# Two attention layers on one core: value weights loaded first and copied by ScalarE, batch 0's value product ahead of f and g, eight fillers for ten, and a new order on every engine

## The chip, the cores and the metric

One core of a Trainium2 chip runs the kernel. The metric is the device time of one execution in microseconds; lower is better. A core has five engines that run beside each other, each working off its own list of instructions in order: TensorE (PE; its weight loads are shown as PEld), VectorE (DVE), ScalarE (ACT), GpSimd (POOL) and SyncE (SP, which here only starts transfers). They wait for each other by semaphores. TensorE writes its results to PSUM, which has eight banks.

## The reference

Four batches of 128 channels x 256 positions go through two layers.

```
# layer 0, per batch x [C=128, S=256]
norm = (x - mean) / sqrt(var + 1e-5)              # over the 256 positions
F, G, H = f_w @ norm + f_b, g_w @ norm + g_b, h_w @ x + h_b
att  = softmax(F.T @ G, axis=-1)                  # 256 x 256
x1   = o_w @ (H @ att.T) + o_b + x
# layer 1: 8 heads of 16 channels; emb is a fixed 64 x 256 table
qk   = concat(x1, emb).T                          # 256 x 192
q, k, v = qk @ Wq, qk @ Wk, x1.T @ Wv
o    = softmax(q k.T / 4) v                       # per head
y    = (o @ Wout + bout).T + x1
```

## The kernel before, in words

The lists of all engines are written out by hand: each engine's block (SP, POOL, ACT, DVE, PE) defines small steps and then calls them in the order in which that engine does them. What a step waits for is a semaphore that another engine's step raises. PSUM banks are given by tables of numbers at the top (F_BANK, SCORE, MAX_T and so on); `take` on TensorE waits, before a bank is written, for the step that last reads its old contents.

**Layer 0.** SP loads x batch by batch; ACT's queue loads the weights: `wf` in two pieces (first f, g and the five bias columns, then h and o), then the embedding weights `we` and the second layer's `ws`. While nothing is there, TensorE multiplies ten tiles of zeros, the fillers (`keep_warm`). h and o are multiplied into one matrix w_ho on TensorE (`value_weights`, L835), copied out of PSUM on VectorE (L522). VectorE makes the statistics of a batch (`norm_stats`), POOL the reciprocal root, VectorE the normalised batch xn (`normalise`, L516). TensorE then makes f and g (`f_and_g`, L789, L791), whose biases are added by ACT or DVE on the way out of PSUM. `energy` (L800) multiplies them, the maxima are taken on DVE (`tile_max`, `first_max`), the exponentials on ACT (`tile_exp`, `first_exp`), the reciprocals of the sums on DVE, and the scaling (`scale_tile`) on whichever of ACT, DVE and POOL has it in its list. `attention_T` (L816) transposes the result on TensorE, `values` (L782) makes x times w_ho for two batches at a time, and `first_out` (L827) multiplies both. `residual` on DVE (L562) adds bias and x: this is x1.

**Layer 1.** q and k of a batch come from `project` (L869), for batch 0 from `embed_first` and `project_first` (L853, L861); the part of the embedding is made once (`embed_once`, L844) and copied out. q and k are cut into three bf16 parts each (part 0, 1, 2: round, subtract, round, subtract), and transfers put six pairs of parts under each other into `stack` (`stack_block`, L199; for batch 0 in two halves by heads, `side` 0 and 1, so twelve transfers; for the others six). So a score is one bf16 matmul over 96 rows. The transfers are started by SP, ACT and POOL as their lists say; POOL's own have a semaphore of their own (POOL_STACKS). `scores(n)`, n = 0 to 31 (L892), makes two heads of one half batch; `second_max` on DVE (L583) takes the maxima. After eight heads' halves `max_parts` on POOL cuts the maxima into two bf16 parts, `transposed_max` on TensorE turns them, `maxT_copy` copies them out, and `shift` on SP puts them into the stack as two further rows. `scores_T` (L922) then makes the transposed scores with the maxima taken off, `second_exp` on ACT (L424) the exponentials, `attend` (L958) the product with v, which carries a column of ones for the sums. DVE turns the result in blocks (`turn`), POOL divides by the sums, DVE turns back, `second_out` (L991) multiplies with Wout. The second half of batch 3 is done in two halves by positions (`last_exp`, `half_attend` L971, `half_turn` L618, `half_norm`, `half_turn_back` L644, `half_out` L997, `half_finish` L657), so that the end is short.

Of the kernel before, what the change touches and what calls it, by code (L numbers as in the profile page):

```python
# [23 lines left out]
B, C, S = 4, 128, 256  # L24
# [17 lines left out]
WARM = 10  # L42
RAW_OUT = (0, 1, 2)
F_BANK, G_BANK = (1, 4, 2, 1), (2, 1, 4, 0)
ENERGY, ENERGY_SECOND = (0, 6, 2, 6), 2
ATT_T, ATT_T_SECOND, VAL = (5, 5, 3, 4), 7, (1, 2)
FIRST, VALUE = (0, 5, 4, 1), (7, 4, 7, 6)
WEIGHT_BANK, EMB_BANKS, QK_FIRST, QK = 7, (7, 3), (6, 1), (1, 5, 5, 2)
SCORE = (4, 1, 2, 0, 0, 6, 4, 3, 0, 6, 1, 7, 6, 1, 3, 2, 3, 1, 2, 3, 1, 3, 2, 1, 2, 1, 2, 1, 0, 2, 1, 0)
SCORE_T = (2, 4, 4, 6, 4, 6, 4, 6, 4, 6, 4, 6, 4, 0, 3, 6)  # L50
MAX_T = (5, 5, 7, 4, 5, 0, 5, 1)
OUT, LAST_OUT = (6, 0, 3), (5, 4)
AV = ((0, 0), (3, 3), (2, 2), (5, 0))
AV_LAST = (2, 1)
POOL_STACKS = ((0, 5, 1), (1, 5, 0), (2, 2, 0), (2, 4, 0), (3, 1, 0))


def attention_layers(nc, x, w_first, w_second, w_emb, const, const16, ones, out):
    ctx = ExitStack()
    with ctx:  # L60
# [14 lines left out]
        f_wT, g_wT, h_w, o_wT = (wf[:, i:i + C] for i in (0, C, 2 * C + BIASES, 3 * C + BIASES))  # L75
# [141 lines left out]
        def val_copy(eng, copy, two):  # L217
            eng.wait_ge(val_done, two + 1)
            copy(v_first[:, 2 * two:2 * two + 2, :, :].rearrange("p b t c -> p (b t c)"),
                         bank(VAL[two])).then_inc(val_ready[two], 1)  # L220
# [54 lines left out]
        def _(sp):  # L275
# [20 lines left out]

            stack_block(sp, 0, 0, 0)
            stack_block(sp, 0, 5, 0)
            stack_block(sp, 0, 3, 1)
            stack_block(sp, 0, 1, 0)  # L300
            stack_block(sp, 0, 2, 1)
            stack_block(sp, 0, 4, 1)
            stack_block(sp, 0, 0, 1)
# [12 lines left out]
            stack_block(sp, 3, 2)  # L316
            shift(3)
            stack_block(sp, 3, 5)
# [11 lines left out]
        def _(pool):  # L330
# [24 lines left out]

            scale_tile(1, 1)
            part1_of_first(pool, pool.tensor_copy, 0)
            scale_tile(2, 1)
            first_rest(pool, 1)
            pool_stack(0, 5, 1)  # L360
            last_part(pool, 1)
            scale_tile(3, 1)
            pool_stack(1, 5)
# [8 lines left out]
            pool_stack(3, 1)  # L372
            last_part(pool, 3)
            max_parts(pool, 3)
            max_parts(pool, 4)
# [388 lines left out]
        def _(pe):  # L764
# [404 lines left out]
```

## Time and profile before

| | us |
|---|---|
| median of 3 runs (60.75 to 61.43) | 61.07 |
| the profiled execution | 61.3 |
| its span | 59.5 |
| PE busy, 432 instructions | 53.7 (90%) |
| PEld busy | 36.1 (61%) |
| DVE busy, 112 instructions | 45.9 (77%) |
| ACT busy, 66 instructions | 34.3 (58%) |
| POOL busy, 45 instructions | 23.8 (40%) |

The span runs from the first instruction of the program to the last; what the execution's own time has beyond it lies around the program. A busy TensorE need not be TensorE at its peak, because matmuls are pipelined and their ends are modelled. In the chain that ended last TensorE holds 72% of the span, DMA 11%, VectorE 6%. An fp32 matmul shows as two instructions, so four products of 128 columns are x8 in a row of the trace.

### The profile page before, as it was taken

The numbers are of one execution on the slowest core, as the hardware profiler recorded it, in microseconds if no ns is written. First come the engines' busy times: TensorE is split into PE (matmuls) and PEld (weight loads), VectorE is DVE, ScalarE is ACT, GpSimd is POOL, SyncE is SP. The second block draws the span as 40 slices with busy tenths as digits, with TensorE's granted clock in tenths as the row PEclk, the third lists the DMA queues.
The fourth block names the chain that finished last, engine by engine and source line by source line (L and its number), as shares of the span: only waits on it lengthen the run. The fifth ranks groups of instructions, "written<-read, shape, count | busy, mean of one in ns | idle before, by whom it ended". The sixth has DMA issues, their size and how long they took to land.

```text
span 59.5 us, 1260 instructions
## 1 busy us (share of the span) xinstructions
PE 53.7 (90%) x432; PEld 36.1 (61%) x432; DVE 45.9 (77%) x112; ACT 34.3 (58%) x66; POOL 23.8 (40%) x45
## 2 busy tenths in 40 slices
PE   3997999999999999879999999996999999999620
PEld 1336688767768988558855784843573556456300
DVE  0066798998998689998999989994888768468740
ACT  0810564830335778374289986769594995998300
POOL 6107030072201699995789870202002040373520
PEclk9999999999999999999999999999999999999997
DMA  0698700000036443595381366530000000002033
GB/s 0 167 338 302 242 12 0 0 0 0 0 113 175 129 108 113 118 264 146 90 216 55 94 173 145 133 85 6 0 3 0 3 11 3 0 0 79 31 125 119
DMA packets 7463, 5.35 MB, mean 90 GB/s; under 512 B 850, under 2 KB 7058, under 8 KB 7458
## 3 DMA queue, kind: packets, MB, share of 16 engines
q1 hardware_dynamic: 5266, 3.12, 18.8%
q10 hardware_dynamic: 1968, 1.58, 8.6%
q0 software_dynamic: 224, 0.59, 3.5%
q8 instruction: 3, 0.05, 0.4%
q14 instruction: 2, 0.02, 0.1%
HBM read 1.58 MB, written 0.52 MB: 35 GB/s over the span
## 4 chain that ended last, share of the span: by engine, by line
PE 72%; DMA 11%; DVE 6%; ACT 2%; issue 2%; SPq 1%; DVEq 0%
PE psum L892 11%; PE psum L922 9%; PE psum L958 9%; DMA stack<-qk_part 6%; PE psum L827 6%; PE psum L800 6%; PE psum L869 5%; DMA x_sb<-x 5%; PE psum L789 4%; PE psum L878 3%; PE psum L816 3%; PE psum L782 3%; PE psum L791 3%; PE psum L903 2%; PE psum L991 2%
## 5 line engine op out<-in xcount | busy, mean ns | idle before, releaser
L583 DVE TENSOR_REDUCE neg_max<-psum 128x2 f32<-128x512 f32 x32 | 20.4, 684 | 2.8 <-PE psum L892 2.6
L424 ACT ACTIVATE probs<-psum 128x1024 f32<-128x1024 f32 x14 | 14.2, 1019 | 1.8 <-PE psum L922 1.3
L892 PE MATMUL psum<-stack 96*128 96x256 bf16 x64 | 10.7, 274 | 0.9 <-DMA stack<-qk_part 0.5
L922 PE MATMUL psum<-stack 98*128 98x256 bf16 x64 | 9.3, 273 | 0.0
L958 PE MATMUL psum<-probs,v_sb 128*32 128x256 f32 x112 | 8.2, 386 | 0.0
L892 PEld LDWEIGHTS psum<-stack 96*128 96x128 bf16 x64 | 5.4, 97 | 4.4 <-DVE neg_max L583 1.2
L922 PEld LDWEIGHTS psum<-stack 98*128 98x128 bf16 x64 | 5.8, 97 | 2.6 <-issue 1.9
L337 POOL TENSOR_TENSOR rstd<-var_eps,neg_half 128x1 f32<-128x1 f32 x4 | 2.3, 587 | 8.7 <-DVE var_eps L512 8.7
L270 POOL CAST max_part<-neg_max 128x8 bf16<-128x8 f32 x7 | 1.4, 197 | 8.7 <-DVE neg_max L583 8.6
L983 PE MATMUL psum<-warm 128*128 128x512 bf16 x10 | 3.8, 562 | 0.9 <-DVE warm L660 0.9
L341 POOL TENSOR_TENSOR o_norm_T<-o_T,sum_rec 128x256 f32<-128x256 f32 x3 | 1.9, 644 | 5.9 <-DVE sum_rec L594 5.9
L827 PE MATMUL psum<-att_T,v_first 128*128 128x256 f32 x16 | 4.3, 390 | 0.0
L354 POOL TENSOR_SCALAR att_n<-att,exp_rec 128x256 f32<-128x256 f32 x3 | 2.8, 924 | 3.5 <-DVE exp_rec L532 3.4
L262 ACT COPY max_T<-psum 8x256 bf16<-8x256 bf16 x7 | 2.5, 359 | 2.8 <-PE psum L903 2.8
L958 PEld LDWEIGHTS psum<-probs,v_sb 128*32 128x32 f32 x112 | 3.2, 108 | 1.6 <-issue 1.2
L800 PE MATMUL psum<-g_sb,f_sb 128*128 128x256 f32 x16 | 4.1, 380 | 0.0
L224 ACT COPY att_T<-psum 128x512 f32<-128x512 f32 x3 | 1.8, 586 | 3.9 <-PE psum L816 3.9
L209 POOL TENSOR_TENSOR qk_part<-qk_rest,qk_part 128x512 bf16<-128x512 f32 x3 | 3.6, 1188 | 0.8 <-ACT qk_part L248 0.7
L204 POOL TENSOR_TENSOR qk_rest<-qk,qk_part 128x512 f32<-128x512 f32 x3 | 3.5, 1154 | 0.9 <-ACT qk_part L244 0.8
L508 DVE BATCH_NORM_STATS2 stats<-x_sb 128x6 f32<-128x256 f32 x4 | 1.7, 421 | 2.6 <-DMA x_sb<-x 2.6
L404 ACT ACTIVATE att<-psum,neg_max 128x256 f32<-128x256 f32 x6 | 2.8, 474 | 1.5 <-DVE neg_max L527 1.5
L199 POOL DMA_DIRECT2D stack<-qk_part x5 | 3.3, 655 | 0.2 <-ACT qk_part L248 0.2
(93 smaller groups left out, 96.1 us busy)
## 6 DMA issues: line engine op xcount, KB each, us to landing
stack<-qk_part SPq DMA_DIRECT2D x11, 128.0 KB, 2.5
x_sb<-x SPq DMA_DIRECT2D x4, 128.0 KB, 3.6
stack<-qk_part POOLq DMA_DIRECT2D x4, 128.0 KB, 2.6
out<-out_sb SPq DMA_DIRECT2D x4, 128.0 KB, 1.7
stack<-qk_part SPq DMA_DIRECT2D x7, 64.0 KB, 2.1
ws<-w_second ACTq DMA_DIRECT2D x1, 384.0 KB, 5.8
stack<-qk_part ACTq DMA_DIRECT2D x3, 128.0 KB, 2.5
we<-w_emb ACTq DMA_DIRECT2D x1, 256.0 KB, 4.8
```

What stands on the lines that cost most here:

```text
L199: eng.dma_start(stack[blk:STACK:BLOCKS, b, heads, :, :], qk_part[rows, b, q_at:k_at + 1:k_at - q_at, :]).then_inc(done[b][side or 0], 16)
L204: eng.tensor_tensor(qk_rest[:, b, :, :], qk[:, b, :, :], part(b, 0), ALU.subtract).then_inc(rest_ready[b], 1)
L209: eng.tensor_tensor(part(b, 2), qk_rest[:, b, :, :], part(b, 1), ALU.subtract).then_inc(part2_ready[b], 1)
L424: act.activation(probs[:, b % 2, c // TILES, c % TILES, :, :].rearrange("p j s -> p (j s)"), bank(at, 2).rearrange("p k n -> p (k n)"), AC ...
L583: dve.tensor_reduce(neg_max2[:, b, t, h:h + 2], bank(SCORE[n]).rearrange("p (h s) -> p h s", h=2), axis=AX.X, op=ALU.max, negate=True).the ...
L800: last = pe.matmul(bank(at)[:, t * S:(t + 1) * S], f_sb[:, b, t * P:(t + 1) * P], g_sb[:, b, :], start=True, stop=True)
L827: last = pe.matmul(bank(FIRST[b])[:, 0:S], v_first[:, b, t, :], att_T[:, b, t, :], start=(t == 0), stop=(t == TILES - 1))
L869: last = pe.matmul(bank(QK[b])[:, i * S:(i + 1) * S], w, x1[:, b, :], start=True, stop=True)
L892: last = pe.matmul(bank(SCORE[n])[:, i * S:(i + 1) * S], q_stack[0:STACK, b, h + i, t * P:(t + 1) * P], k_stack[0:STACK, b, h + i, :], sta ...
L922: last = pe.matmul(bank(at + j // 2)[:, (j % 2) * S:(j % 2 + 1) * S], k_stack[0:STACK + SHIFT, b, head, t * P:(t + 1) * P], q_stack[0:STAC ...
L958: last = pe.matmul(bank(AV[b][g])[j * ROWS:(j + 1) * ROWS, g * S:(g + 1) * S], v_sb[:, b, t, PER * g + j, :, :].rearrange("p i d -> p (i d)"),
L983: pe.matmul(bank(where), warm[:].to_broadcast([P, P]), warm[:].to_broadcast([P, BANK]), start=True, stop=True)
```

## The change

The halves of `w_first` change places: h, o and the biases are loaded first, f and g second. ACT instead of DVE copies w_ho and makes its bias. Seven fillers stand at the start and one behind the value weights. `values` works on one batch at a time; batch 0's stands ahead of `f_and_g(0)`. `embed_once` stands right behind `energy(0)`. Both scalings of batch 1 are on POOL, and so is one more subtraction of batch 0 (`last_of_first`). The banks, the issuing engines of the stack blocks (POOL_STACKS has two half blocks of batch 0 and two blocks each of batches 2 and 3) and the order on each engine are new. The copies of the last maxima go from DVE to ACT, and `second_out(1)` stands behind the first `half_attend` pair.

```diff
-WARM = 10
+WARM, WARM_MORE = 7, 1
-POOL_STACKS = ((0, 5, 1), (1, 5, 0), (2, 2, 0), (2, 4, 0), (3, 1, 0))
+POOL_STACKS = ((0, 4, 0), (0, 0, 1), (2, 2, 0), (2, 4, 0), (3, 2, 0), (3, 0, 0))
-        f_wT, g_wT, h_w, o_wT = (wf[:, i:i + C] for i in (0, C, 2 * C + BIASES, 3 * C + BIASES))
+        f_wT, g_wT, h_w, o_wT = (wf[:, i:i + C] for i in (2 * C + BIASES, 3 * C + BIASES, 0, C))
...
             stack_block(sp, 1, 0)
             stack_block(sp, 1, 1)
-            stack_block(sp, 1, 4)
+            stack_block(sp, 1, 2)
             stack_block(sp, 1, 3)
-            stack_block(sp, 2, 0)
             shift(0)
             stack_block(sp, 2, 5)
             shift(1)
+            stack_block(sp, 3, 4)
             stack_block(sp, 3, 3)
             shift(2)
-            stack_block(sp, 3, 0)
-            stack_block(sp, 3, 4)
-            stack_block(sp, 3, 2)
+            stack_block(sp, 3, 5)
             shift(3)
-            stack_block(sp, 3, 5)
+            stack_block(sp, 3, 1)
...
+            def value_weights():
+                act.wait_ge(w_ho_done, 1)
+                act.copy(w_ho[:], bank(WEIGHT_BANK)[:, 0:C]).then_inc(w_ho_ready, 1)
+                act.activation(bias_ho[:], bank(WEIGHT_BANK)[:, C:C + 1], ACT.Identity, bias=o_b).then_inc(bias_ho_ready, 1)
+
-            act.dma_start(wf[:, 0:2 * C + BIASES], w_first[:, 0:2 * C + BIASES]).then_inc(fg_in, 16)
-            act.dma_start(wf[:, 2 * C + BIASES:], w_first[:, 2 * C + BIASES:]).then_inc(ho_in, 16)
+            act.dma_start(wf[:, 0:2 * C + BIASES], w_first[:, 0:2 * C + BIASES]).then_inc(ho_in, 16)
+            act.dma_start(wf[:, 2 * C + BIASES:], w_first[:, 2 * C + BIASES:]).then_inc(fg_in, 16)
...
-            act.wait_ge(fg_in, 16)
-            f_bias(0)
+            act.wait_ge(ho_in, 16)
+            value_weights()
             f_bias(1)
-            g_bias(1)
             tile_exp(0)
+            embed_copy(act, act.copy, 0)
             tile_exp(1)
+            scale_tile(0, 0)
             attT_tile(act, act.copy, 0)
             val_copy(act, act.copy, 0)
+            embed_copy(act, act.copy, 1)
             first_exp(1)
...
             second_exp(2, 2)
+            maxT_copy(act, act.copy, 7)
             second_exp(2, 3)
...
-            def values(two):
-                take(VAL[two], val_ready[two], 1)
-                if two == 0:
+            def values(b):
+                two, i = b // 2, b % 2
+                if i == 0:
+                    take(VAL[two], val_ready[two], 1)
+                if b == 0:
                     pe.wait_ge(w_ho_ready, 1)
...
             keep_warm(7, WARM)
-            pe.wait_ge(fg_in, 16)
             value_weights()
+            keep_warm(4, WARM_MORE)
+            values(0)
             f_and_g(0)
```

TensorE, from its first instruction to the transposes of batch 0 (L983/L989 are the fillers, L782/L787 the value products, L850 the embeddings):

```order
L983 MATMUL psum<-warm 128x512 x10
L835 MATMUL psum<-wf 128x128
L836 MATMUL psum<-wf 128x1
L789 MATMUL psum<-xn,wf 128x256
L791 MATMUL psum<-xn,wf 128x256
L789 MATMUL psum<-xn,wf 128x256
L791 MATMUL psum<-xn,wf 128x256
L800 MATMUL psum<-g_sb,f_sb 128x256 x2
L782 MATMUL psum<-w_ho,x_sb 128x128 x4
L800 MATMUL psum<-g_sb,f_sb 128x256 x2
L816 MATMUL psum<-ident,att_n 128x128 x4
```

The same stretch with the change:

```order
L989 MATMUL psum<-warm 128x512 x7
L841 MATMUL psum<-wf 128x128
L842 MATMUL psum<-wf 128x1
L989 MATMUL psum<-warm 128x512
L787 MATMUL psum<-w_ho,x_sb 128x128 x2
L796 MATMUL psum<-xn,wf 128x256
L798 MATMUL psum<-xn,wf 128x256
L796 MATMUL psum<-xn,wf 128x256
L798 MATMUL psum<-xn,wf 128x256
L807 MATMUL psum<-g_sb,f_sb 128x256 x2
L850 MATMUL psum<-we 128x256 x2
L787 MATMUL psum<-w_ho,x_sb 128x128 x2
```

Two of the four value products moved ahead of f and g; the other two stand behind the embeddings, and energy(1) follows them.

POOL, from the reciprocal roots to the first maxima (L354/L353 is a scaling, L204 and L209 subtractions of batch 1, L199 a stack block), before:

```order
L337 TENSOR_TENSOR rstd<-var_eps,neg_half 128x1 x4
L354 TENSOR_SCALAR att_n<-att,exp_rec 128x256
L258 CAST qk_part<-qk_rest 128x256
L354 TENSOR_SCALAR att_n<-att,exp_rec 128x256
L204 TENSOR_TENSOR qk_rest<-qk,qk_part 128x512
L199 DMA stack<-qk_part 16x4x512
L209 TENSOR_TENSOR qk_part<-qk_rest,qk_part 128x2x256
L354 TENSOR_SCALAR att_n<-att,exp_rec 128x256
L199 DMA stack<-qk_part 16x8x512
L270 CAST max_part<-neg_max 128x2x4
```

And with the change:

```order
L336 TENSOR_TENSOR rstd<-var_eps,neg_half 128x1 x4
L353 TENSOR_SCALAR att_n<-att,exp_rec 128x256 x2
L214 TENSOR_TENSOR qk_part<-qk_rest,qk_part 128x256
L199 DMA stack<-qk_part 16x8x256
L353 TENSOR_SCALAR att_n<-att,exp_rec 128x256
L199 DMA stack<-qk_part 16x8x256
L204 TENSOR_TENSOR qk_rest<-qk,qk_part 128x512
L209 TENSOR_TENSOR qk_part<-qk_rest,qk_part 128x2x256
L353 TENSOR_SCALAR att_n<-att,exp_rec 128x256
L270 CAST max_part<-neg_max 128x2x4
```

POOL now scales both halves of batch 1, makes a third part of batch 0 and starts two half blocks of batch 0 ahead of its work on batch 1.

## Rows read from the trace of the kernel before

**Rows 1.** Stretches: length, busy time (instructions) per engine, clock, DMA share, GB/s.

```profile
35.00:40.00 5.00, 4.89 (x62) 3.29 (x60) 4.91 (x9) 3.62 (x6) 0.79 (x4) 1.00 0.46 118
```

**Rows 2.** Timeline of PE, first 6 us: start, length, line, idle before.

```profile
0.91 3.84 PE L983 MATMUL psum<-warm 128*128 128x512 bf16 x10 [0.91 <-DVE warm L660]
4.59 0.38 PE L835 MATMUL psum<-wf 128*128 128x128 f32 x2
...
5.44 0.70 PE L789 MATMUL psum<-xn,wf 128*128 128x256 f32 x2 [0.35 <-DVE xn L516]
```

**Rows 3.** Timeline of PE, at 25 and at 41 us.

```profile
25.50 0.38 PE L892 MATMUL psum<-stack 96*128 96x256 bf16 x2 [0.39 <-issue]
...
41.33 0.61 PE L892 MATMUL psum<-stack 96*128 96x256 bf16 x4 [0.46 <-DMA stack<-qk_part]
```

**Rows 4.** Waits of the weight loads: us in total, times, longest.

```profile
PEld psum L869 <- DVE x L562: 0.7, 2, 0.5
```

**Rows 5.** Timeline of PE from 4.5 us: the last two fillers.

```profile
4.15 0.60 PE L983 MATMUL psum<-warm 128*128 128x512 bf16 x2
```

**Rows 6.** Timeline of ACT's queue at the start.

```profile
0.73 0.41 ACTq L436 DMA_DIRECT2D wf<-w_first  x1
```

**Rows 7.** Transfers of the first weights: issuing queue, KB, us to landing.

```profile
wf<-w_first ACTq DMA_DIRECT2D x1, 130.5 KB, 2.9
wf<-w_first ACTq DMA_DIRECT2D x1, 128.0 KB, 3.2
```

**Rows 8.** Timeline of ACT: a copy, an exponential of batch 1, one of batch 3.

```profile
10.58 0.37 ACT L229 COPY att_T<-psum 128x256 f32<-128x256 f32 x1 [1.01 <-PE psum L816]
...
11.32 0.49 ACT L404 ACTIVATE att<-psum,neg_max 128x256 f32<-128x256 f32 x1
...
49.88 1.02 ACT L424 ACTIVATE probs<-psum 128x1024 f32<-128x1024 f32 x1 [0.68 <-PE psum L922]
```

**Rows 9.** The chain that ended last, in order of time: start, length, piece.

```profile
8.34 0.95 PE psum L782 x8
...
12.62 0.63 PE psum L844 x4
13.25 0.43 PE psum L853 x4
...
26.00 0.27 PE psum L903 x2
...
53.26 0.63 PE psum L991 x2
```

**Rows 10.** Timeline of POOL: a scaling, an issue, a subtraction.

```profile
12.76 0.93 POOL L354 TENSOR_SCALAR att_n<-att,exp_rec 128x256 f32<-128x256 f32 x1
...
21.70 0.72 POOL L199 DMA_DIRECT2D stack<-qk_part  x1
22.50 1.15 POOL L209 TENSOR_TENSOR qk_part<-qk_rest,qk_part 128x512 bf16<-128x512 f32 x1
```

**Rows 11.** Transfers: all; issued at 21.3, at 37.5; queue 8 from 22.6, from 38.5.

```profile
stack<-qk_part SPq DMA_DIRECT2D x11, 128.0 KB, 2.5
stack<-qk_part SPq DMA_DIRECT2D x7, 64.0 KB, 2.1
...
stack<-qk_part POOLq DMA_DIRECT2D x1, 64.0 KB, 3.7
...
stack<-qk_part SPq DMA_DIRECT2D x1, 128.0 KB, 3.8
...
q8 instruction: 1, 0.02, 32.4%
...
q8 instruction: 1, 0.02, 7.4%
```

**Rows 12.** Timeline of DVE: score maxima three and four; the one at 41.76.

```profile
23.51 1.27 DVE L583 TENSOR_REDUCE neg_max<-psum 128x2 f32<-128x512 f32 x2
...
41.76 0.69 DVE L583 TENSOR_REDUCE neg_max<-psum 128x2 f32<-128x512 f32 x1 [1.00 <-PE psum L892]
```

More of the change, by code:

```diff
@@ L217, in val_copy @@
         def val_copy(eng, copy, two):
-            eng.wait_ge(val_done, two + 1)
+            eng.wait_ge(val_done, 2 * two + 2)
             copy(v_first[:, 2 * two:2 * two + 2, :, :].rearrange("p b t c -> p (b t c)"),
@@ L371, in _ @@
             max_parts(pool, 2)
-            pool_stack(3, 1)
             last_part(pool, 3)
             max_parts(pool, 3)
+            pool_stack(3, 2)
+            pool_stack(3, 0)
             max_parts(pool, 4)
@@ L740, in _ @@
             sum_reciprocal(0)
-            maxT_copy(dve, dve.tensor_copy, 7)
+            turn(1)
             turn_back(0)
-            turn(1)
             sum_reciprocal(1)
@@ L772, in take @@
                 reader[where] = [(ready, count)] + ([(also, count)] if also else [])
-            def values(two):
-                take(VAL[two], val_ready[two], 1)
-                if two == 0:
-                    pe.wait_ge(w_ho_ready, 1)
-                for i in range(2):
-                    b = 2 * two + i
-                    pe.wait_ge(x_in[b], 16)
-                    for t in range(TILES):
-                        last = pe.matmul(bank(VAL[two])[:, i * S + t * P:i * S + (t + 1) * P], x_sb[:, b, t * P:(t + 1) * P], w_ho[:],
-                                         start=True, stop=True)
+            def values(b):
[3 more added lines that the diff above has]
+                if b == 0:
+                    pe.wait_ge(w_ho_ready, 1)
+                pe.wait_ge(x_in[b], 16)
+                for t in range(TILES):
+                    last = pe.matmul(bank(VAL[two])[:, i * S + t * P:i * S + (t + 1) * P], x_sb[:, b, t * P:(t + 1) * P], w_ho[:],
+                                     start=True, stop=True)
                 last.then_inc(val_done, 1)
             def f_and_g(b):
+                if b == 0:
+                    pe.wait_ge(fg_in, 16)
                 pe.wait_ge(xn_ready, b + 1)
@@ L1006, in _ @@
             energy(0)
-            values(0)
+            embed_once()
+            values(1)
             energy(1)
@@ L1011, in _ @@
             first_out(0)
-            embed_once()
+            values(2)
             embed_first()
@@ L1019, in _ @@
             project(1)
-            values(1)
+            values(3)
             attention_T(2)
@@ L1024, in _ @@
             scores(1)
+            first_out(2)
             scores(2)
[L1026 removed]
             project_v(0)
@@ L1033, in _ @@
             scores(5)
+            scores(6)
             first_out(3)
-            scores(6)
+            project_v(2)
             scores(7)
-            project_v(2)
             project(3)
@@ L1056, in _ @@
             scores(17)
+            scores(18)
+            attend(0, 1)
+            transposed_max(3)
+            attend(0, 2)
             scores_T(0, 3)
-            scores(18)
             scores(19)
-            transposed_max(3)
-            attend(0, 1)
-            attend(0, 2)
             scores(20)
@@ L1065, in _ @@
             scores(21)
+            scores_T(1, 1)
             scores(22)
-            scores_T(1, 1)
-            scores(23)
             transposed_max(4)
             attend(0, 3)
+            scores(23)
             attend(1, 0)
@@ L1102, in _ @@
             attend(3, 1)
-            second_out(1)
             half_attend(0, 0)
             half_attend(1, 0)
+            second_out(1)
             half_attend(0, 1)
```

111 lines of the change are left out of this document (54 added, 57 removed).

## The prediction

> **What bounds the kernel now.** I read the stretches first. Between 35 and 40 us TensorE is busy for 4.89 of 5 us and VectorE for 4.91 [rows 1]: the bound is shared, and a change that shortens one of the two alone is worth little there. Then the start of TensorE's timeline: ten fillers from 0.91, the product of the value weights from 4.59, an idle 0.35 until the first normalised batch lets f begin at 5.44 [rows 2], and from there an almost closed row of matmuls. Behind 5.44 a microsecond is therefore gained in three ways only: work moved ahead of 5.44, one of the few visible waits removed, or the end shortened. The visible waits are 0.39 ahead of the scores at 25.50 and 0.46 ahead of those at 41.33 [rows 3]; the weight loads of the projection (L869) waited 0.7 in two places for the residual that VectorE makes [rows 4].
>
> **Front.** Fillers: the eight from 0.91 to 4.15 took 3.24, 0.41 each, and the last two, 4.15 to 4.59, 0.22 each [rows 2, 5]. Seven end at about 3.8. The weights: the first load of wf is issued at 0.73 and lands 2.9 later, at 3.6; the second, issued behind it, lands 3.2 after its issue, at 4.4 [rows 6, 7]. The value weights now sit in the first, so their product can run from 3.8 to about 4.4 (it took 4.59 to 5.09, and some of it now goes at the slower pace). f and g need the second load only at 5.44. The copy of the product moves to ScalarE, whose nearest copy, twice as wide, took 0.37 [rows 8]; half of it below and all of it above are the bounds, I take 0.3, hidden in part by the eighth filler. Half of the 0.95 that both value products took [rows 9], 0.47, then fits between 4.75 and 5.3, ahead of the 5.44 that the statistics of x set. Neither the chain through x nor its loads change, so f still starts at 5.44: two fillers fewer save nothing by themselves, and **the front gains 0.45**, the batch-0 product. f of batch 0 goes to VectorE, which has nothing else until g. g of batch 1 goes to VectorE behind the two maxima and ends near 9.2; energy(1) can't start before 9.4, since the embeddings (0.63) and batch 1's value product (0.47) now stand ahead of it, behind the 8.34 at which energy(0) ended [rows 9].
>
> **Batches 0 and 1.** The embedding products are taken apart. The first pair took 0.63 and the second, right behind it, 0.43 [rows 9]; I charge the second, now alone, 0.2 more: gain 0.25 left. project_first begins near 13.7, where it did behind the second pair, with batch 2's value product (0.45) done besides: lead about 0.5. The scaling of batch 1 was shared by POOL, which took 0.93 for its half [rows 10], and VectorE. Now POOL makes both halves, one behind the other. The exponentials of batch 1 start behind a later maximum, ScalarE's two copies and the second embedding copy, at 12.1 instead of 11.32 [rows 8]; with 1.0 for the two (0.49 each) and VectorE's reciprocal behind its residual, POOL has its factor at 13.4 and the second half at 15.25. TensorE comes to those transposes at about 14.7 and stops after the first half: a **new wait of 0.35**. The lead falls to 0.1. It comes back with the residual waits of 0.7 [rows 4]: batch 2's value product and embed_first stand ahead of project_first, values(3) behind project(1), and the residuals have more matmuls ahead of their readers. I count 0.5 of the 0.7 as recovered, lead 0.6.
>
> **Stacks of batch 0.** The first scores need six half blocks. SP issues its four from about 15.6, one every 0.7 (POOL's issue took 0.72 [rows 10]), the last at 17.7. POOL issues one behind its subtraction, at about 16.6. The subtraction of 128x256 on POOL isn't in the trace; between half of the 1.15 of one twice as wide and the 0.93 of the scaling [rows 10] I take 0.6, since the operation is the same as the former. A half block of SP takes 2.1 to land [rows 11], so SP's last is there at 19.8. POOL's is the unknown: its only half block took 3.7 [rows 11]. So this one lands between 18.7 and 20.3, and TensorE arrives at 19.9. I take 19.5, as the 3.7 has a cause of its own: the block was issued at 21.70 [rows 10], and a packet of instructions, 0.02 MB on queue 8, was moved between 22.6 and 22.9 [rows 11]. The Trainium skill, Runtime: NRT & Kernel Launch, section Instruction fetch mechanics, says that a sequencer fetches its next block over a DMA queue of its own while it executes, and that the cost is mostly hidden. By that rule 3.7 would be the block's own, the first scores would wait 0.4, and the time would be 60.4 instead of 60.0; the two waits beside such packets speak for the rows.
>
> **Waits removed.** The block that held the scores at 25.50 is now issued by SP; the two half blocks of POOL are issued before 20 and land by 23.7 even at 3.7, and the scores are due at 24.5. **The 0.39 goes.** Late next is transposed_max(0), at 26.00 before [rows 9]: VectorE's third and fourth score maxima, 23.51 to 24.78 before, can start only at 23.2 [rows 12], as the exponentials of batch 3 come late for it, and end at 24.5; POOL's two small steps I take at 0.6, half of what lay between 24.78 and 26.00 with a scaling and a DMA issue among them. TensorE waits from 24.7 to 25.1. Lead there 0.9, at the first scores of batch 1 some 0.8. The last block of batch 3 took 3.8 to land where such blocks take 2.5, again with a packet on queue 8 beside it [rows 11]. Now two of batch 3's blocks go to POOL and one stands behind shift(3), issued at about 36.3; at 2.5 it lands at 38.8, at 3.8 at 40.1, and TensorE comes for it at 40.2. **The 0.46 goes**, by a hair if a fetch meets it again. VectorE's wait of 1.00 ahead of its maximum at 41.76 [rows 12] says that it was ahead of TensorE by then, so it follows. Lead at the first scores of batch 3: 1.1.
>
> **End.** second_out(1), 0.63 at 53.26 [rows 9], moves behind the first half of the last attention, so that VectorE's first half turn can start about 0.4 sooner; its own queue (last_turn, its reciprocal, the norm put behind) passes 0.3 of it on to the last product. Bounds 0 and 0.5. The copy of the last maxima, 0.37 at most, goes from VectorE to ScalarE; ScalarE was idle for 0.68 ahead of the exponential at 49.88 [rows 8], which hides it; without that cover it costs its 0.37.
>
> **Sum.** 1.1 and 0.3 are 1.4. The landing of POOL's half block can take back 0.4, and three hand-offs of the walk (second transposes of batch 0, scores of batch 0, last block of batch 3) have margins of 0.1 or less. Between 1.0 and 1.4 I take 1.1, near the lower end, because misses add up and gains don't. The profiled execution: its span of 59.5 becomes 58.4, its 61.3 us 60.2. It lies 0.2 above the median of 61.07, so **60.0 us**.
>
> **Rivals.**
> - All as walked, and an end 0.5 shorter: a gain of 1.7 to 1.9, 59.3. For it: VectorE is no bound behind 41.76. Against: every margin must hold.
> - VectorE keeps the middle. Its maxima start 0.3 sooner (23.2 for 23.51), and in 35 to 40 it is as full as TensorE; POOL's two scalings and the new banks cost what the waits gave. Gain 0.3, 60.8. Against: the wait of 1.00. This is also the case in which the change does not do what it says, and only clears the front.
> - Slower by the clock. 512 columns in 0.41 are the level of 1.2 GHz, in 0.22 that of 2.4 GHz; it rose after TensorE had run fillers without a pause since 0.91 [rows 2, 5]. With seven fillers it has small products and short holes from 3.8 on. Should it be at the low level during 5.44 to 8.34, the 2.9 of work there would cost up to 2.9 more; at 2.0 the time is 62.0. From a loss of 1.1 the gain is gone, from 1.7 the kernel is slower by over 1%. Against: value weights, filler and product fill 1.2 of the 1.6 us to 5.44, as much as fillers and value weights did before. The Trainium skill, TensorE: Matmul & The Clock Gate, section What's actually happening, states the rule behind it: the low level is the default, and activity releases it; so it speaks against cutting fillers.
>
> **Chances.** The forecast, 59.4 to 60.4, 0.52; more gain, 59.0 to 59.4, 0.14; VectorE keeps the middle, 60.4 to 61.4, 0.24; the clock 0.07; some other new wait of over 1.7, 0.03. One per cent, about what a measurement can tell here, is 0.6: faster is under 60.46, slower over 61.68. Faster 0.52 and 0.14 and 0.02 of the third, 0.68; same 0.22; slower 0.10. The range 59.2 to 61.1 leaves out the slow cases (0.10), the lowest corner (0.06) and the top of the third (0.04).
>
> **What would show it.** Right: batch 0's value product before 5.5, f of batch 0 still near 5.44; no wait at scores(4) and at batch 3's first scores; a gap of about 0.35 inside the transposes of batch 1 and of 0.4 at transposed_max(0); VectorE's first half turn some 1.4 sooner. Wrong: fillers 0.41 apart behind 4.2, or f and g at half pace; a wait at scores(0) over 0.4; a stack block of 3.7 that TensorE waits for; ScalarE late for the first score exponentials.

## The result and the profile after

The changed kernel takes 61.52 us (median of 20 runs, 61.13 to 62.32); the kernel before, timed beside it, 61.35 (60.47 to 62.28). The ratio is 1.0083 [1.0051, 1.0114]: slower by 0.8%, where 60.0 us was forecast and 61.1 was the end of the range. A ratio here leaves out runs more than 1.5% above the fastest of the same kernel (9 of the 20 before, 3 of the 20 after), so it lies above what the medians of all runs give, which is 0.3%. Both profiled spans are 59.5 us (executions of 61.3 before, 61.52 after).

In the changed kernel's lines L898 holds the score products (L892 before), L928 the transposed ones, L964 the attends, L596 VectorE's score maxima. The start of TensorE's timeline in the changed kernel, against [rows 2]: start, length, line, idle before.

```profile
3.87 0.63 PE L841 MATMUL psum<-wf 128*128 128x128 f32 x2
4.30 0.42 PE L842 MATMUL psum<-wf 128*128 128x1 f32 x2
...
5.13 0.71 PE L787 MATMUL psum<-w_ho,x_sb 128*128 128x128 f32 x4 [0.18 <-ACT w_ho L398]
5.68 0.60 PE L796 MATMUL psum<-xn,wf 128*128 128x256 f32 x2
```

The batch-0 value product stands ahead of f, as forecast, but f begins 0.24 later than before. POOL's two scalings, and TensorE's transposes that wait for the second:

```profile
13.79 1.84 POOL L353 TENSOR_SCALAR att_n<-att,exp_rec 128x256 f32<-128x256 f32 x2 [1.90 <-DVE exp_rec L545]
```

```profile
15.68 0.44 PE L823 MATMUL psum<-ident,att_n 128*128 128x128 f32 x2 [0.24 <-POOL att_n L353]
```

The first row of weight loads below answers to [rows 3]: at scores(4) the wait is gone (weight load at 25.21, PE at 25.32). At scores(8), 29.11, a weight load waits for a stack block, which it did not in the kernel before:

```profile
25.21 0.21 PEld L898 LDWEIGHTS psum<-stack 96*128 96x128 bf16 x2
...
29.11 0.11 PEld L898 LDWEIGHTS psum<-stack 96*128 96x128 bf16 x2 [0.33 <-DMA stack<-qk_part]
```

In the middle VectorE now runs dry twice, waiting for TensorE's scores; before, nine maxima followed one another there without a pause, 34.35 to 40.13. Before, and after:

```profile
34.35 5.78 DVE L583 TENSOR_REDUCE neg_max<-psum 128x2 f32<-128x512 f32 x9 [0.23 <-PE psum L892]
```

```profile
37.32 2.53 DVE L596 TENSOR_REDUCE neg_max<-psum 128x2 f32<-128x512 f32 x4 [0.46 <-PE psum L898]
40.25 0.69 DVE L596 TENSOR_REDUCE neg_max<-psum 128x2 f32<-128x512 f32 x1 [0.40 <-PE psum L898]
```

And the end: VectorE's second half turn and its last sums, and SP's issues of the last two stores.

```profile
54.95 0.32 DVE L631 STREAM_TRANSPOSE o_T<-psum 128x128 f32<-128x128 f32 x1 [0.29 <-PE psum L977]
...
56.27 0.80 DVE L670 SCALAR_TENSOR_TENSOR out_sb<-psum,wf,x 128x128 f32<-128x128 f32 x2
```

```profile
56.85 0.33 SPq L291 DMA_DIRECT2D out<-out_sb  x1
57.23 0.43 SPq L295 DMA_DIRECT2D out<-out_sb  x1
```

Starts of the same work on TensorE, in us (two executions of each kernel; the second of "before" is the one of 60.71 us below):

| work | before, 61.3 | before, 60.71 | after, 61.52 | after, 61.60 |
|---|---|---|---|---|
| f(0) | 5.44 | 5.46 | 5.68 | 5.75 |
| project_first | 13.62 | 13.63 | 14.10 | 14.18 |
| scores(0) | 20.36 | 20.38 | 20.61 | 20.68 |
| scores(4) | 25.50 | 25.73 | 25.32 | 25.39 |
| scores(8) | 29.05 | 29.09 | 29.11 | 29.20 |
| scores(24) | 41.33 | 40.75 | 41.16 | 41.24 |
| last store's issue | 57.25 | 56.67 | 57.23 | 57.31 |

By stretches, from the first execution of the changed kernel:

| us gained (minus: lost) | forecast | against 61.3 | against 60.71 |
|---|---|---|---|
| up to scores(0) | 0.6 | -0.25 | -0.23 |
| scores(0) to scores(24) | 0.5 | 0.42 | -0.18 |
| scores(24) to the last store | 0.3 | -0.15 | -0.15 |

### The profile page after: what moved, and what is told of

Same layout as the page of the kernel before. It is cut to its first block, busy times and chain, and to the rows that moved or that the text cites. A ratio compares the mean times of both kernels' runs of the same rounds, so it can differ in the third digit from the quotient of the medians.

```text
span 59.5 us, 1254 instructions
## 1 busy us (share of the span) xinstructions
PE 54.8 (92%) x430; PEld 35.6 (60%) x430; DVE 43.7 (73%) x103; ACT 36.4 (61%) x74; POOL 25.5 (43%) x47
## 2 busy tenths in 40 slices
DMA packets 7159, 5.35 MB, mean 90 GB/s; under 512 B 850, under 2 KB 6738, under 8 KB 7154
## 4 chain that ended last, share of the span: by engine, by line
PE 86%; DVE 4%; POOL 3%; issue 1%; ACT 0%; ACTq 0%
PE psum L898 13%; PE psum L964 12%; PE psum L928 12%; PE psum L834 6%; PE psum L807 6%; PE psum L989 5%; PE psum L875 5%; PE psum L823 4%; POOL att_n L353 3%; PE psum L787 3%; PE psum L884 3%; PE psum L796 3%; PE psum L798 3%; PE psum L909 2%; PE psum L977 2%; PE psum L997 2%
## 5 line engine op out<-in xcount | busy, mean ns | idle before, releaser
L596 DVE TENSOR_REDUCE neg_max<-psum 128x2 f32<-128x512 f32 x32 | 20.4, 684 | 1.9 <-PE psum L898 1.7
L898 PE MATMUL psum<-stack 96*128 96x256 bf16 x64 | 11.0, 274 | 0.1
L928 PE MATMUL psum<-stack 98*128 98x256 bf16 x64 | 9.4, 273 | 0.0
L964 PE MATMUL psum<-probs,v_sb 128*32 128x256 f32 x112 | 8.5, 388 | 0.0
L898 PEld LDWEIGHTS psum<-stack 96*128 96x128 bf16 x64 | 5.4, 98 | 3.9 <-DVE neg_max L596 1.3
L928 PEld LDWEIGHTS psum<-stack 98*128 98x128 bf16 x64 | 5.7, 97 | 2.8 <-issue 2.1
L353 POOL TENSOR_SCALAR att_n<-att,exp_rec 128x256 f32<-128x256 f32 x4 | 3.7, 922 | 3.0 <-DVE exp_rec L545 3.0
L989 PE MATMUL psum<-warm 128*128 128x512 bf16 x8 | 3.5, 598 | 0.9 <-DVE warm L673 0.9
L209 POOL TENSOR_TENSOR qk_part<-qk_rest,qk_part 128x512 bf16<-128x512 f32 x3 | 3.5, 1158 | 1.5 <-ACT qk_part L248 1.5
L199 POOL DMA_DIRECT2D stack<-qk_part x6 | 4.0, 689 | 0.0
L204 POOL TENSOR_TENSOR qk_rest<-qk,qk_part 128x512 f32<-128x512 f32 x3 | 3.5, 1157 | 1.3 <-DVE qk_part L244 1.1
L964 PEld LDWEIGHTS psum<-probs,v_sb 128*32 128x32 f32 x112 | 2.8, 108 | 1.8 <-issue 1.4
L603 DVE STREAM_TRANSPOSE o_T<-psum 128x512 f32<-128x512 f32 x3 | 2.1, 691 | 1.7 <-PE psum L964 1.7
```

The source lines that it names most:

```text
L199: eng.dma_start(stack[blk:STACK:BLOCKS, b, heads, :, :], qk_part[rows, b, q_at:k_at + 1:k_at - q_at, :]).then_inc(done[b][side or 0], 16)
L204: eng.tensor_tensor(qk_rest[:, b, :, :], qk[:, b, :, :], part(b, 0), ALU.subtract).then_inc(rest_ready[b], 1)
L209: eng.tensor_tensor(part(b, 2), qk_rest[:, b, :, :], part(b, 1), ALU.subtract).then_inc(part2_ready[b], 1)
L353: pool.tensor_scalar_mul(att_n[:, b, t, :], att[:, b, t, :], exp_rec[:, b, t:t + 1]).then_inc(att_ready[b][t], 1)
L596: dve.tensor_reduce(neg_max2[:, b, t, h:h + 2], bank(SCORE[n]).rearrange("p (h s) -> p h s", h=2), axis=AX.X, op=ALU.max, negate=True).the ...
L898: last = pe.matmul(bank(SCORE[n])[:, i * S:(i + 1) * S], q_stack[0:STACK, b, h + i, t * P:(t + 1) * P], k_stack[0:STACK, b, h + i, :], sta ...
```

## The experiments

Two theories at the start. First: the lead was lost in the early hand-offs (POOL's two scalings, embeddings taken apart), and a lead that is won there reaches the end. Second: TensorE's new order between scores(16) and scores(24) sets the time, whatever arrives there.

### Each suspected place by itself

**Embeddings together again**, in the changed kernel.

```diff
- energy(0); embed_once(); values(1)      (TensorE)
- embed_first(); project_first()
+ energy(0); values(1)
+ embed_first(); embed_once(); project_first()
  (ScalarE: both embedding copies behind first_exp(1), g_bias(2))
```

> The changed kernel with the embedding products back together ahead of project_first and their two copies behind batch 1's exponentials. First theory (the lead is lost early, in hand-offs of batches 0 and 1, and later work passes on what arrives): energy(1) starts 0.6 sooner, batch 1's exponentials 0.3 to 0.6 sooner, so the second transposes of batch 1 end some 0.5 sooner than at 16.12, and the time falls by 0.3 to 0.5 against the changed kernel. Second theory (TensorE's order between scores(16) and scores(24) sets the time, whatever arrives): the early stretch gains the same 0.5, the first scores of batch 3 stay at 41.3, and the time is within 0.1.

61.98 us, ratio 1.0114 [1.0065, 1.0163]. The profiled execution, 63.03 us, is one of its three longest, and shows why a part cannot be read from it:

```profile
22.31 0.11 PEld L898 LDWEIGHTS psum<-stack 96*128 96x128 bf16 x2 [1.97 <-DMA stack<-qk_part]
```

scores(0) waited for one share of a stack block, which landed at 22.27 with the 15 others there by 20.4; a 16 KB packet of instructions on queue 8 held a DMA engine for 0.93 from 20.20. The transposes of batch 1 ended 0.33 sooner, but f too had begun 0.33 sooner (5.35): up to there, taking the embeddings apart costs nothing that this execution shows; behind it nothing can be said.

**One scaling of batch 1 back on VectorE.**

```diff
- scale_tile(1, 0)                                   (POOL)
+ first_reciprocal(1); scale_tile(1, 0); f_bias(2)   (VectorE)
```

> The changed kernel with one of batch 1's two scalings back on VectorE, behind its reciprocal. First theory: the wait of 0.24 inside batch 1's transposes and the late start of POOL's second half (13.79 and 1.85 for both) go; those transposes end 0.6 to 0.9 sooner than at 16.12, the time falls by 0.4 to 0.6. Second theory: the same gain at 16 us, but nothing of it left at the first scores of batch 3 (41.3); time within 0.1.

61.46 us, ratio 1.0040 [0.9989, 1.0091]. The transposes run through in one piece. scores(0) comes 0.37 sooner (20.24), scores(4) 0.25. Of the 0.37, 0.09 was there ahead of those transposes (14.98 for 15.07), as f began 0.13 sooner in this execution (5.55), so the scaling wins 0.28. At scores(8) all of it is gone, 29.10 for 29.11:

```profile
14.98 0.60 PE L823 MATMUL psum<-ident,att_n 128*128 128x128 f32 x4
```

```profile
29.10 0.11 PEld L898 LDWEIGHTS psum<-stack 96*128 96x128 bf16 x2 [0.56 <-DMA stack<-qk_part]
```

The wait for batch 1's last block grew by nearly what was won at scores(4) (0.33 to 0.56). The first theory is right on the hand-off, and here its lead does not reach the end.

**TensorE's order from scores(12) to scores(24) as before**, with its banks.

```diff
  banks SCORE[12:24], SCORE_T[2], MAX_T[2:], VALUE[3] of before
  scores(17); scores_T(0, 3); scores(18); scores(19); transposed_max(3); attend(0, 1); attend(0, 2)
  scores(22); scores_T(1, 1); scores(23); transposed_max(4); attend(0, 3)
```

> The changed kernel with TensorE's order from scores(12) to scores(24), and the banks of that stretch, as they were in the kernel before. First theory: nothing arrives earlier, so the time is within 0.2 of the changed kernel. Second theory: VectorE's idle 0.46 at 37.3 and 0.40 at 40.2 go, the first scores of batch 3 start 0.4 to 0.8 sooner than at 41.3, and the time falls by 0.4 to 0.6.

61.41 us, ratio 1.0030 [0.9973, 1.0088], but the profiled execution took 60.92: scores(24) at 40.57 instead of 41.16, the span 58.9. VectorE's dry stretches are gone:

```profile
35.49 4.51 DVE L596 TENSOR_REDUCE neg_max<-psum 128x2 f32<-128x512 f32 x7
39.91 0.71 DVE L603 STREAM_TRANSPOSE o_T<-psum 128x512 f32<-128x512 f32 x1
```

Of the 0.59, 0.09 was there at scores(8) (29.02 for 29.11), ahead of the edit. From scores(8) to scores(24) it takes 11.55 us instead of 12.05, so the new order and its banks cost 0.50 in the middle, as the second theory has it (the 60.71 execution of the kernel before takes 11.66). By the median this kernel gains only 0.1 on the changed one, by the ratios 0.3; what the longer of its runs (to 62.01) met, no profile shows.

**The front alone, in the kernel before** (fillers, loads, value products and ScalarE's copy as in the change).

> The kernel before with the front of the change alone: h and o loaded first, copied by ScalarE, eight fillers, batch 0's value product ahead of f and g; bank 3 for the value products of the first two batches, all else as before. As the prediction had it: f starts at 5.44 and the time falls by 0.4. As the trace of the changed kernel has it (fillers at the slow pace until 4.08, value product ending only at 5.84): f starts 0.3 to 0.4 late, what is left is 0.1 to 0.2 at the end of energy(0), and the time is within 0.2 of the kernel before.

61.56 us, ratio 1.0052 [0.9992, 1.0111]. f begins at 5.50, energy(1) 0.47 sooner (8.65 for 9.12): the forecast 0.45 is there. But f and g of batch 2 behind the transposes of batch 0 begin only 0.11 sooner (10.42 for 10.53), scores(0) 0.11 sooner, and scores(24) not at all (41.40). The rest is lost at those transposes. They wait for the scaled exponentials of batch 0, which go back to energy(0), and energy(0) begins at 7.30 as before:

```profile
10.10 0.20 PEld L823 LDWEIGHTS psum<-ident,att_n 128*128 128x128 f32 x2 [0.20 <-DVE att_n L543]
```

### What the executions share and what they don't

**The changed kernel a second time.**

> The changed kernel unaltered, for a second profile. In its first profile the last stack block of batch 1 had 15 of its 16 shares by 27.59 us and the 16th at 29.07, beside a 16 KB instruction packet that held one DMA engine from 26.76 to 27.72, and scores(8) began at 29.11. If the packet belongs to the program (first theory), it comes again at 26.7 to 26.8 and scores(8) at 29.0 to 29.1. If it comes at other times in other executions, scores(8) lies elsewhere, 0.3 or more off.

61.60 us, ratio 1.0056 [0.9996, 1.0116]. The packet came again, at 26.84; block 29.15; scores(8) 29.20; both idle stretches of VectorE came again too, 0.45 and 0.40.

**The kernel before a second and a third time.**

> The kernel before unaltered, for a second profile. Its runs lie in two clusters, 60.5 to 61.1 us and 61.3 to 61.8. Theory that its waits of 0.39 us at scores(4) and 0.46 us at scores(24) are there only in executions where an instruction packet meets a stack block: an execution of the lower cluster shows neither or one of them, and is shorter than the first profile's 61.3 us by what it lacks. Rival, that both waits belong to the program: both are there again whatever the time.

> The kernel before once more, for a third profile: as for the second. If its time lies in the lower cluster and both waits are there, the clusters have another cause, at the start of the execution or in VectorE's stretch.

The second took 60.71 us, its span 58.9. The wait at scores(4) is there again, but not the one at scores(24). Weight loads of the first and of the second execution:

```profile
41.32 0.33 PEld L892 LDWEIGHTS psum<-stack 96*128 96x128 bf16 x4 [0.74 <-DMA stack<-qk_part]
```

```profile
25.70 0.13 PEld L892 LDWEIGHTS psum<-stack 96*128 96x128 bf16 x2 [0.81 <-issue]
...
40.30 0.33 PEld L922 LDWEIGHTS psum<-stack 98*128 98x128 bf16 x4 [0.41 <-issue]
40.64 0.43 PEld L892 LDWEIGHTS psum<-stack 96*128 96x128 bf16 x4
```

The block that took 3.8 to land in [rows 11] takes 2.3 here; the packet that came at 38.63 in the first execution comes at 40.14, when the block has landed (39.83). Transfers issued at 37.2 to 38, first and second execution (KB each, us to landing):

```profile
stack<-qk_part SPq DMA_DIRECT2D x1, 128.0 KB, 3.8
```

```profile
stack<-qk_part SPq DMA_DIRECT2D x1, 128.0 KB, 2.3
```

The third took 61.52 us, again without the 0.46, but with a late front: TensorE was still at the slower pace in f's first matmul, and energy(0)'s last began at 8.80 for 7.96.

```profile
3.02 2.34 PE L983 MATMUL psum<-warm 128*128 128x512 bf16 x5
5.15 0.64 PE L835 MATMUL psum<-wf 128*128 128x128 f32 x2
...
5.87 1.11 PE L789 MATMUL psum<-xn,wf 128*128 128x256 f32 x2
```

So the spread of the kernel before has two causes in view: whether a packet meets batch 3's last block (0.46), and when the pace rises (up to 0.84). A wait at scores(4) stood in all three (0.39, 0.61, 0.60).

**Batch 3's blocks spread as in the change, in the kernel before.**

```diff
- SP (3,3) (3,0) (3,4) (3,2) (3,5), POOL (3,1)
+ SP (3,4) (3,3) (3,5) (3,1), POOL (3,2) (3,0)
```

> The kernel before with batch 3's stack blocks spread over the queues as in the change, nothing else. If the wait of 0.46 us at scores(24) was the late block alone (as the prediction's term has it), scores(24) begins at 40.85 to 40.95 instead of 41.33 and the span is 59.0 to 59.1. If VectorE or another late share stands behind it, scores(24) begins at 41.2 to 41.4 and the span stays at 59.4 to 59.6.

61.66 us, ratio 1.0015 [0.9937, 1.0093]. The block lands at 41.45, with a packet at 38.82, and the wait is back:

```profile
41.49 0.33 PEld L892 LDWEIGHTS psum<-stack 96*128 96x128 bf16 x4 [0.81 <-DMA stack<-qk_part]
```

The new distribution doesn't remove the wait: the last block is issued at 37.58 (37.49 before). What goes with the wait is the packet's place. Of the six profiled executions of the kernel before and its three variants (front, blocks, end), three have the wait, with the packet at 38.6 to 38.8, and three lack it, with the packet at 40.1 to 41.0.

**The end alone, in the kernel before.**

```diff
- second_out(1); half_attend(0, 0); half_attend(1, 0)
+ half_attend(0, 0); half_attend(1, 0); second_out(1)
  (VectorE's order at the end, maxT_copy(7) on ScalarE)
```

> The kernel before with the end of the change alone (the second output projection of batch 1 behind the first half attends, VectorE's order at the end, the last copy of the maxima on ScalarE). The prediction's term gives 0.3 us: from scores(24) to the span's end 17.9 instead of 18.2. Theory that the output projection of batch 2, its residual sum and the issue of its store hold the last store: 18.2 to 18.4, no gain or a loss of up to 0.2.

61.94 us, ratio 1.0095 [1.0050, 1.0140]. From scores(24) to the last store's issue it takes 16.07 us (40.84 to 56.91); the kernel before takes 15.92 in each of two executions, the changed one 16.07. The end loses 0.15. By the ratio the kernel loses more than that; what the rest is, its one profile (60.95 us) does not show.

### Together

**Scaling on VectorE and the middle order of before**, and the same **with four fillers cut into quarters**, which puts 12 matmuls more into TensorE's stream in the same time.

> The changed kernel with the middle order of TensorE as before and with the scaling of batch 1's first tile on VectorE, both edits together. Theory that the last block of batch 1 (its 16th share late beside an instruction packet) sets scores(8): the 0.37 us that the scaling wins at scores(0) ends there, scores(8) at 29.0 to 29.1 and the rest as with the middle order alone, scores(24) at 40.5 to 40.6, the profiled span 58.8 to 59.0. Rival, that the lead of the front passes once VectorE isn't the bound in the middle: scores(24) at 40.2 to 40.3, span 58.5 to 58.6.

```diff
- keep_warm(7, 7)                        (7 x 512 columns)
+ keep_warm(7, 3); keep_warm(7, 4, 4)    (3 x 512, 16 x 128)
```

> The kernel with both edits, and four of the seven fillers cut into four of 128 columns each, so that TensorE's stream has 12 matmuls more in the same time. If the place of the 16 KB instruction packet follows TensorE's stream, it moves from 26.7 to about 25 or earlier, batch 1's last block lands near 27.6, and scores(8) begins at 28.7 to 28.8 (then VectorE or the projections set it), the span 0.3 below that of the kernel with both edits. If it doesn't follow that stream, all checkpoints stay within 0.1 of that kernel.

60.62 us, ratio 0.9889 [0.9832, 0.9947], and 60.56, ratio 0.9893 [0.9823, 0.9963]: both beat both kernels beside them (the changed one 1.0056). The first's profiled execution had a late front (f at 6.15), so spans are read from scores(0): to scores(8) 8.56 us, to scores(24) 20.11 (the changed kernel 20.55). With quartered fillers, whose f began at 5.56, scores(24) begins at 40.36, between the two expectations (40.57 with the middle order alone): once the middle is as before, 0.2 of the scaling's 0.28 passes. The packet, about 26.8 in the changed kernel, came at 22.73, batch 1's last block from SP, issued at 24.5 to 24.7, took 3.1 instead of 4.4 to 4.6, and the wait at scores(8) is gone. Transfers of the changed kernel and of the one with quartered fillers:

```profile
stack<-qk_part SPq DMA_DIRECT2D x1, 128.0 KB, 4.4
```

```profile
stack<-qk_part SPq DMA_DIRECT2D x1, 128.0 KB, 3.1
```

scores(8) still follows scores(0) by 8.54, and the time is the same. So the packet moved with this edit of TensorE's stream, in one execution. The wait beside it goes with 0.3 in the kernel with the scaling alone (8.86 from scores(0) to scores(8)); here its absence saves nothing.

**Store of batch 2 from ScalarE's queue**, on the first of these.

```diff
- store(2)                                      (SP)
+ act.wait_ge(out_ready[2], 1); act.dma_start(out[2], ...)
```

> The kernel with both edits (middle order of before, scaling on VectorE), and the store of batch 2 issued from ScalarE's queue instead of SP's, where its issue of 0.34 us ends just before the last store's. If that issue holds the last store, the last store is issued 0.10 to 0.15 sooner, from scores(24) to the span's end 18.2 instead of 18.34. If half_finish holds it, nothing changes.

60.68 us, ratio 0.9899 [0.9835, 0.9963]. The last store is issued 15.95 after scores(24) instead of 16.07, 0.12 sooner as expected; the median does not show it.

```profile
56.10 0.36 ACTq L515 DMA_DIRECT2D out<-out_sb  x1
```

```profile
56.35 0.33 SPq L295 DMA_DIRECT2D out<-out_sb  x1
```

### Which part of the middle, and the fillers

**scores(19) ahead of the two attends; scores(23) ahead of attend(0, 3); both**, with the change's banks.

```diff
- attend(0, 1); transposed_max(3); attend(0, 2); scores_T(0, 3); scores(19)
+ scores_T(0, 3); scores(19); transposed_max(3); attend(0, 1); attend(0, 2)
```

```diff
- scores(21); scores_T(1, 1); scores(22); transposed_max(4); attend(0, 3); scores(23)
+ scores(21); scores(22); scores_T(1, 1); scores(23); transposed_max(4); attend(0, 3)
```

> The changed kernel with one hand-over of the middle as before: scores_T(0, 3) and scores(19) ahead of transposed_max(3), attend(0, 1) and attend(0, 2), banks untouched. In the changed kernel VectorE stands idle 0.46 us before scores(19)'s maxima and 0.40 before scores(23)'s. Theory that the place of scores(19) makes the first: it goes, scores(24) begins at 40.7 to 40.8 instead of 41.16, the span is 59.1. Rival, that banks or the second place make it: scores(24) stays at 41.1 to 41.2.

> The changed kernel with the other hand-over as before: scores(23) ahead of transposed_max(4) and attend(0, 3), banks untouched. If each place costs by itself, the idle 0.40 us goes and scores(24) begins at 40.75 to 41.0. If the first place holds the chain, VectorE's idle time only moves and scores(24) stays at 41.1 to 41.2.

> Both hand-overs as before, banks and all else as in the change. If these two places are the whole of the 0.59 us that TensorE's order of before won, scores(24) begins at 40.5 to 40.6 and the span is 58.9 to 59.0. If the banks or the place of project_v(3) have a part in it, 40.7 or later.

The first fell: 62.36 us, ratio 1.0177 [1.0104, 1.0249]. VectorE's idle stretches grew to 0.70 and 0.66, because the earlier scores_T(0, 3) stops TensorE:

```profile
36.40 0.60 PE L928 MATMUL psum<-stack 98*128 98x256 bf16 x4 [0.55 <-ACT probs L430]
```

In the change's table scores_T(0, 2) and scores_T(0, 3) use the same two banks (6 and 7; before, 4 and 5 for one and 6 and 7 for the other), so the second waits for ScalarE's exponential of the first. The second held: 61.13 us, ratio 1.0007 [0.9954, 1.0060], scores(24) at 40.71, from scores(0) to there 20.09 us instead of 20.55, the 0.40 gone, the 0.46 still there:

```profile
37.25 3.08 DVE L596 TENSOR_REDUCE neg_max<-psum 128x2 f32<-128x512 f32 x5 [0.46 <-PE psum L898]
```

Both together: 61.85 us, ratio 1.0103 [1.0052, 1.0153], 20.64. From scores(8) on, which the edits leave untouched, the changed kernel takes 12.05 us to scores(24), the one with scores(23) moved 11.67, and with the banks and the whole order of before it is 11.55. So the place of scores(23) costs 0.38. The banks, which forbid the early scores(19), and the rest of the order cost 0.12 more, though the idle 0.46 is the longer of the two.

**Five fillers instead of seven.**

> The changed kernel with five fillers at the start instead of seven. If the slow fillers hold the value weights' product (first theory of the front), it begins at 3.6 instead of 3.87, f at 5.44 to 5.5, and all that follows to scores(0) comes 0.2 sooner. If the work ahead of f is held by the time at which the granted clock's higher pace sets in, f begins no sooner, or later where that pace comes later.

63.36 us, ratio 1.0304 [1.0213, 1.0394]. In the profiled execution, the longest of its four (64.12 us), TensorE stood idle for 0.72 until the weights landed, and the slow pace (0.43 a matmul of 256 columns, where 0.22 is usual) lasted past 9 us:

```profile
3.96 0.80 PE L841 MATMUL psum<-wf 128*128 128x128 f32 x2 [0.72 <-DMA wf<-w_first]
...
6.40 1.06 PE L796 MATMUL psum<-xn,wf 128*128 128x256 f32 x2
7.25 1.06 PE L798 MATMUL psum<-xn,wf 128*128 128x256 f32 x2
8.11 1.06 PE L796 MATMUL psum<-xn,wf 128*128 128x256 f32 x2
```

energy(0)'s last matmul began at 10.46 instead of 8.05. So the seven fillers are not what holds the front. With a hole in them the higher pace came later here than in any execution without one.

**Two moves only: scores(23), and the scaling on VectorE.**

> The changed kernel with two moves only: scores(23) ahead of transposed_max(4) and attend(0, 3), and the scaling of batch 1's first tile on VectorE. If these two places are what the change gave back (0.45 us in the middle, 0.37 in the front where batch 1's last block allows it), the time is that of the kernel with the whole middle order as before: 60.5 to 60.8, ratio to before 0.985 to 0.993, from scores(0) to scores(24) 20.1 us. If the remaining idle 0.46 us of VectorE ahead of scores(19)'s maxima holds it, 60.9 to 61.2.

60.89 us, ratio 0.9958 [0.9916, 1.0001], between the two expectations. scores(24) follows scores(0) by 20.31, not 20.1. The wait at scores(8) is there, 0.33, and so is VectorE's idle 0.46; from scores(8) to scores(24) it takes 11.67, as with scores(23) alone. By the medians, which are from different sessions, the two moves bring 0.6 of the 0.9 us that the scaling brings with the whole middle order of before.

## Why the prediction was wrong

Four steps failed: the lead of 0.6 at scores(0), which was a delay of 0.25; VectorE that "follows", where the new order costs 0.50; the 0.46, which the next execution of the kernel before did without; and the end, -0.15 for +0.3. What came out is nearest to its second rival, "VectorE keeps the middle" (60.8), at a worse price. That rival priced POOL's scalings and the new banks, which came to 0.28 and 0.12 at most; the place of scores(23), 0.38, it did not name.

- **Base.** The median of three runs, 61.07, is 61.35 in twenty. And "the 0.46 goes" counted a wait that the profiled execution had and the next two did not. In the execution of 60.71 it is already gone, scores(24) stands at 40.75, and the changed kernel's 41.16 is 0.41 behind. The words "by a hair if a fetch meets it again" saw the cause, but the sum took the 0.46 as a property of the program. The block's issue was put at 36.3 and came at 37.22; it landed at 40.45, in time for a scores(24) at 41.16, but later than the forecast 40.2. (The walk's 0.8 and 0.46 make 1.26 at scores(24); 1.1 was taken, so its steps and its sum differ by 0.16.)
- **Front, +0.45.** The order came as forecast: seven fillers end at 3.87 (forecast 3.8), the batch-0 product runs from 5.13 (forecast 4.75 to 5.3), and f follows at 5.68. Two things were missed. The first is the pace. The value weights took 0.21 a matmul, twice the 0.11 of before: that of the 1.2 GHz level. (The profile's clock column reads 1.00 in these stretches; the pace is read off the starts of the matmuls.) In the kernel before, fillers filled the slow stretch: a rise near 4.9 still left f at 5.46. Over all profiled executions f begins at 5.35 to 6.21 with this front, median 5.67 of 13, and at 5.37 to 5.87 with that of before, median 5.44 of 5. The second is that the product moved ahead was not what batch 0's transposes wait for: the kernel with the front alone, with its pace up by 3.9, has the whole 0.47 at energy(1) and 0.11 of it behind those transposes.
- **The clock rival** had the mechanism and a wrong trigger: seven fillers without a hole kept the pace down until f began in two executions (6.15, 6.21) and never through f and g; with five and a hole of 0.72 it was down through both, and energy(0)'s last matmul came 2.4 us later, above its 2.0. The Trainium skill, TensorE: Matmul & The Clock Gate, section What's actually happening, says that the low level is the default and activity releases it, and that the moment differs from run to run. This case agrees: in three executions of the kernel before the rise came near 4.0, 4.9 and 6.7 us.
- **Embeddings, −0.2.** Right: the second pair alone takes 0.63 (before 0.43). But with f 0.24 late and values(1) at 0.64 rather than 0.47, project_first begins at 14.10, not 13.7: lead about 0 where 0.5 was counted.
- **New wait in batch 1's transposes.** Right in kind and place, and shown by its removal: POOL has its factor at 13.79 (forecast 13.4), the idle time is 0.24 (forecast 0.35), and 0.28 comes back at scores(0) with the scaling on VectorE.
- **Residual waits, 0.5 of 0.7.** The weight loads of L875 still wait 0.4 for VectorE's residuals, so 0.3 of the 0.7 came back. scores(0) is 0.25 behind, where 0.6 ahead was forecast.
- **POOL's half block.** The choice of 19.5 held in substance: issued at 17.23 (its 128x256 sum took 0.78, not 0.6), it landed 2.3 us later, and scores(0) followed the transposes without a wait. The 0.4 that the Trainium skill's rule on instruction fetches (Runtime: NRT & Kernel Launch, section Instruction fetch mechanics) would have implied did not come. The cost that it calls mostly hidden shows in these traces at the transfers beside a fetch: one packet held a DMA engine for 0.9 to 1.6 us, and the block beside it landed up to 1.9 us late.
- **The 0.39 at scores(4).** Right: gone in both profiled executions of the changed kernel, and there in all three of the kernel before. It bought 0.2 at transposed_max(0) (25.80 for 26.00; forecast lead 0.9), and nothing at scores(8), where batch 1's last block waits beside a packet. That block was no step of the prediction.
- **VectorE "follows".** Wrong, and the step whose removal won most in these runs, 0.50. Its wait of 1.00 at 41.76 [rows 12] came for the most part from TensorE's own wait of 0.46 and was not slack: in the execution without that wait it is 0.38. In the middle it must have a new pair of scores every 0.64 us; the change puts transposed_max(4) and attend(0, 3) ahead of scores(23), 0.38 us on the path, and the new banks keep scores(19) behind two attends, at most 0.12 more. [Rows 1] said that the bound is shared; the order within that stretch was not walked.
- **End, +0.3.** Measured −0.15, below its lower bound of 0. The first half turn does start 0.66 sooner (53.87 for 54.53; 1.4 was the sign, with the whole lead). But the second, which the last store needs too, now waits 0.29 for the half attends that stand behind second_out(1), and counted from scores(24) it starts 0.14 later than before (13.79 for 13.65); the last product comes 0.04 sooner. And second_out(1) delays second_out(2), whose store SP must issue before the last one: with that issue on ScalarE, 0.12 of the 0.15 comes back. The prediction followed the first half through VectorE, and neither the second half nor SP's queue.

## What to carry to other kernels

Before a wait beside an "instruction" packet goes into a sum, look at a second execution: the program alone does not fix the packet's place, and it moved by 1.5 us between two executions of the same program and by 4 with 12 small matmuls. Where two engines are both full, walk the order hand, and ask of each score product what stands between it and the last one; a bank shared by two neighbours can forbid the order that would help. A lead is worth only what the next arrival leaves of it, so follow each gain to the next block that lands and to the queue that issues the last store.

## What was not expected of the hardware

- The rise of TensorE's pace came between 3.9 and 6.7 us in executions that had all run fillers since 0.91; it costs up to 0.84 us (kernel before) where f is caught by it.
- With a hole of 0.72 us in the fillers the slow pace lasted past 9 us in the one execution profiled, and the kernel took 63.36 us for 61.52 (ratio 1.0304 for 1.0083).
- A 16 KB packet of queue 8 comes three times after 15 us in every execution read. Which engine's instructions all of them are for stays open: the first came sooner with 12 matmuls more in TensorE's stream (22.7 for 26.8), but in one experiment an embedding product in another place moved it by 6.6 us, which a count of TensorE's instructions doesn't explain.
